# All output tiles normalised on GpSimd, and a ScalarE step moved between two squares, in a graph-attention block

### What does this kernel compute?

```
def leaky(x, a): return jnp.where(x >= 0, x, a * x)
Wh = h @ W
Whc = Wh.reshape(B, C, k, Fd)                      # k = 64
e = leaky(jnp.squeeze(Whc @ a, -1), 0.2)
blocks = ...                                       # the 64 x 64 diagonal blocks of adj
scores = jax.nn.softmax(blocks * e[..., :, None], axis=-1)
out = jnp.einsum('bcij,bcjf->bcif', scores, Whc)
y = leaky(out @ W1 + b1, 0.01)
y = leaky(y @ W2 + b2, 0.01)
y = y @ W3 + b3
z = y + out
z = (z - mu) / jnp.sqrt(var + 1e-5) * ln_g + ln_b  # mu, var over the last axis
return _layernorm(x + z)                           # without weights
```

### What was edited?

GpSimd normalises all four tiles of every group (but the last), and ScalarE none of them. One semaphore, `o_made`, stands for the two. In ScalarE's loop the layer 1 leaky step `hidden_1(n)` now comes after three of the four squares instead of after all four. After the loop the four squares stay together, and the two normalised tiles there are gone as well.

```
             def store(g):
                 if real(g) and g < LAST:
-                    wait(sync, o_pool_made, g)
-                    if g < LAST - 2:
-                        wait(sync, o_act_made, g)
+                    wait(sync, o_made, g)
...
-            def normalised(g, tiles=TG - 1):
+            def normalised(g):
                 if real(g):
                     wait(pool, nmr_made, g)
                     wait_dma(pool, stored, g - RING)
-                    for s in range(tiles):
+                    for s in range(TG):
                         last = pool.tensor_scalar(o[g % RING][:, s, :], r[g % RING][:, s, :],
                                                   rstd[(g + 1) % RING][:, 1, s:s + 1], nmr[g % RING][:, s:s + 1],
                                                   op0=ALU.mult, op1=ALU.add)
-                    last.then_inc(o_pool_made, 1)
+                    last.then_inc(o_made, 1)
...
-                    wait(dve, o_pool_made, g - RING)
-                    wait(dve, o_act_made, g - RING)
+                    wait(dve, o_made, g - RING)
...
-            def squares(g):
+            def squares(g, tiles):
                 if real(g):
                     wait(act, z_done, g)
                     wait(act, moments_copied, g - 2)
-                    for s in range(TG):
+                    for s in tiles:
                         last = S.activation(sq_junk[:, s, :], z_ps[g % 3][:, s, :], ACT.Square, scale=F ** -0.5,
                                             accum_out=moments[g % 2][:, 0, s, 1:2])
-                    last.then_inc(var1_made, 1)
+                    if s == TG - 1:
+                        last.then_inc(var1_made, 1)
...
-            def normalised(g):
-                if real(g):
-                    wait(act, nmr_made, g)
-                    wait_dma(act, stored, g - RING)
-                    s = TG - 1
-                    S.activation(o[g % RING][:, s, :], r[g % RING][:, s, :], ACT.Identity,
-                                 scale=rstd[(g + 1) % RING][:, 1, s:s + 1], bias=nmr[g % RING][:, s:s + 1]).then_inc(o_act_made, 1)
...
             for n in range(1, LAST):
                 hidden_2(n - 1)
-                normalised(n - 4)
                 sx_copy(n)
                 exponentials(n + 2)
                 leaky_e(n + 3)
-                squares(n - 1)
+                squares(n - 1, range(TG - 1))
                 hidden_1(n)
+                squares(n - 1, range(TG - 1, TG))
                 prob_copy(n + 1)
                 logs(n - 1)
                 root(n - 1)
...
-            normalised(LAST - 4)
-            squares(LAST - 1)
+            squares(LAST - 1, range(TG))
...
-            normalised(LAST - 3)
             squares_half(0)
```

More of the change, by code:

```diff
@@ L147, in program @@
         t_made, u_made, r_made, stats_made, mv_made = sem("t_made"), sem("u_made"), sem("r_made"), sem("stats_made"), sem("mv_made")
-        o_pool_made, o_act_made = sem("o_pool_made"), sem("o_act_made")
+        o_made = sem("o_made")
         o_last_made, stored_last = [sem(f"o_last_made{i}") for i in range(2)], sem("stored_last")
@@ L301, in _ @@
             normalised(LAST - 3)
-            normalised(LAST - 2, TG)
-            normalised(LAST - 1, TG)
+            normalised(LAST - 2)
+            normalised(LAST - 1)
         @block.vector
```

### What did one profiled run look like?

The page is one execution under the profiler, slowest core; times in us unless marked ns, Lnnn a source line. Parts: engine busy times, 40 slices in busy tenths (PEclk is TensorE's granted clock), DMA queues, the critical chain, the costliest instruction groups (busy, mean ns, idle before and its releaser), DMA issues.

```text
span 185.6 us, 4554 instructions
## 1 busy us (share of the span) xinstructions
PE 166.7 (90%) x1014; PEld 126.8 (68%) x1014; DVE 161.3 (87%) x990; ACT 160.3 (86%) x596; POOL 140.2 (76%) x237
## 2 busy tenths in 40 slices
PE   2849899999999999999999999999999999999500
PEld 1335667877777777778777778877777777788300
DVE  1485579999999999999999999999999999877992
ACT  2256699999999999999999999999999999989921
POOL 4233566589988888888888888898888888994331
PEclk9988999999999999999999999999999999999955
DMA  4999999778878666666666666777644111222113
GB/s 105 222 191 198 202 200 210 204 193 221 223 214 240 195 186 191 181 183 182 180 186 175 177 190 184 197 198 202 188 126 149 39 45 57 84 86 64 57 57 113
DMA packets 70091, 30.12 MB, mean 162 GB/s; under 512 B 20016, under 2 KB 70064, under 8 KB 70064
## 3 DMA queue, kind: packets, MB, share of 16 engines
q1 hardware_dynamic: 68496, 29.31, 61.5%
q10 hardware_dynamic: 1568, 0.53, 1.3%
HBM read 21.43 MB, written 8.39 MB: 161 GB/s over the span
## 4 chain that ended last, share of the span: by engine, by line
PE 81%; DVE 5%; ACT 5%; DMA 3%; POOL 2%; issue 2%; SPq 1%; DVEq 0%; ACTq 0%
PE y_ps L818 16%; PE sx_ps L806 15%; PE z_ps L834 14%; PE y_ps L813 14%; PE z_ps L828 14%; PE pt_ps L796 4%; PE z_ps L823 3%; DMA adj<-in_adj 3%; ACT sq_junk L650 1%; DVE stats L419 1%; ACT y L636 1%; POOL score L265 1%; POOL score L259 1%; POOL prob L252 1%; ACT pT L623 1%
## 5 line engine op out<-in xcount | busy, mean ns | idle before, releaser
L279 POOL TENSOR_SCALAR o<-r,rstd,nmr 128x128 f32<-128x128 f32 x95 | 41.3, 448 | 8.0 <-DVE nmr L461 5.7
L806 PEld LDWEIGHTS sx_ps<-pT,x 128*128 128x128 f32 x248 | 33.2, 195 | 15.4 <-issue 13.0
L271 POOL TENSOR_TENSOR u<-x,b_bc 128x512 f32<-128x512 f32 x32 | 40.7, 1275 | 0.0
L402 DVE SCALAR_TENSOR_TENSOR z_ps<-z_ps,rstd,g_bc 128x128 f32<-128x128 f32 x128 | 36.3, 351 | 0.2
L331 DVE CUSTOM_DVE_ANT_0 e_junk<-xe,own_ps 128x128 f32<-128x128 f32 x128 | 34.6, 278 | 1.3 <-DMA xe<-in_x 1.3
L818 PE MATMUL y_ps<-y,W_sb 128*128 128x512 f32 x62 | 34.8, 642 | 0.1
L650 ACT ACTIVATE sq_junk<-z_ps 128x128 f32<-128x128 f32 x124 | 32.5, 276 | 2.0 <-PE z_ps L834 0.7
L806 PE MATMUL sx_ps<-pT,x 128*128 128x128 f32 x248 | 33.7, 280 | 0.5 <-ACT pT L623 0.5
L259 POOL TENSOR_TENSOR score<-adj,e_lk 128x256 f32<-128x256 f32 x32 | 19.6, 613 | 19.0 <-ACT e_lk L616 14.2
L834 PEld LDWEIGHTS z_ps<-W3c,y 128*128 128x128 f32 x248 | 31.5, 191 | 3.1 <-issue 1.0
L834 PE MATMUL z_ps<-W3c,y 128*128 128x128 f32 x248 | 32.9, 275 | 0.7 <-ACT y L642 0.7
(11 more groups left out here) (99 smaller groups left out, 245.9 us busy)
## 6 DMA issues: line engine op xcount, KB each, us to landing
x<-in_x SPq DMA_DIRECT2D x32, 256.0 KB, 3.2
xe<-in_x SPq DMA_DIRECT2D x63, 128.0 KB, 3.5
out<-o SPq DMA_DIRECT2D x31, 256.0 KB, 3.1
adj<-in_adj SPq DMA_DIRECT2D x64, 64.0 KB, 2.8
out<-o SPq DMA_DIRECT2D x2, 128.0 KB, 2.3
W_sb<-in_L_gnn_W ACTq DMA_DIRECT2D x3, 64.0 KB, 3.3
xe<-in_x ACTq DMA_DIRECT2D x1, 128.0 KB, 3.9
W_sb<-in_L_gnn_W SPq DMA_DIRECT2D x1, 64.0 KB, 1.9
```

The costliest lines, as they stand in the source:

```text
L271: pool.tensor_tensor(u[g % 4][:, :, :], xt[g % RING][:, :, :], each_tile(b_bc), ALU.add).then_inc(u_made, 1)
L279: last = pool.tensor_scalar(o[g % RING][:, s, :], r[g % RING][:, s, :], rstd[(g + 1) % RING][:, 1, s:s + 1], nmr[g % RING][:, s:s + 1], op ...
L402: last = V.scalar_tensor_tensor(z, z, rstd[g % RING][:, 0, s:s + 1], g_bc[:, :], op0=ALU.mult, op1=ALU.mult)
L806: last = T.matmul(sx_ps[:, s * P:(s + 1) * P], xt[g % RING][:, s, :], pT[g % 2][:, s, :, :].rearrange("p t i -> p (t i)"), start=True, sto ...
```

### What were the times without the change?

| | |
|---|---|
| median of 3 runs | 188.62 us (186.19 to 188.66) |
| profiled execution, its own time | 187.4 us |
| span of its profile | 185.6 us |
| PE busy | 166.7 us (90%) |
| DVE busy | 161.3 us (87%) |
| ACT busy | 160.3 us (86%) |
| POOL busy | 140.2 us (76%) |
| chain that ended last | PE 81%, DVE 5%, ACT 5%, DMA 3%, POOL 2% |
| normalised tile on GpSimd, L279 | x95, 448 ns each |
| normalised tile on ScalarE, L673 | x29, 482 ns each |

### What did the forecast say?

It took ScalarE's hand-over of y1, pT and y2 to bound the 4.93 us period. Gains and losses summed to nil within 0.05 us a period, so 188.0 us, no change, range 185.3 to 190.3 us.

### Did it help?

The kernel now needs 0.97% more time.

The kernel after took 189.28 us (median of 4 runs, 188.92 to 189.93), the kernel before 188.18 us (4 runs, 186.19 to 188.66). The ratio is 1.0097, with a 95% interval of 1.0058 to 1.0135: about 1.8 us, between 1.1 and 2.5 us. The spans of the profiled executions are 187.1 and 185.6 us.

The account below looks back on a forecast made before the run.

Parts of the forecast that it names:

- the margin of 0.05 us that the sum had allowed: Steady loop: all gains and losses sum to nil within 0.05 us a period, 1.5 us over 30 periods.
- That y1 would start 0.15 us earlier, pT and the root 0.10 us later, and the layer 2 product earlier: ScalarE's loop: y1 at about 101.71 instead of 101.86, pT 102.53, root 103.65 instead of 103.55; layer 2 product a little earlier.
- That y2 would stay in its place: ScalarE's loop, after the root: overlap of about 0.1 us keeps y2 at 103.79 and the period at 4.93 us.
- its strongest way to a loss: Layer 3 product 0.10 us later in each of 30 periods, GpSimd's queue as much again: about 193 us; slower by over 2%, 8%.
- GpSimd's queue: GpSimd's full queue in the loop, within the slower case: adds as much again as the layer 3 product's 0.10 us a period.
- That GpSimd could take the tile: GpSimd's loop: the added 0.448 us tile fits idle time of 0.45 us before the score product and about 0.1 before the shift.
- That taking the tile off ScalarE returns little: ScalarE, before the sx copy: 0.48 us of normalising leaves, but the copy then waits for its product; returns 0.1 us at most.
- That the tail returns 0.3 us: After the loop: may return 0.3 us, since one normalised tile leaves ScalarE just before the last squares.

### Why was the prediction wrong?

The prediction was 188.0 us with no change. The time of 189.28 us lies inside its range of 185.3 to 190.3 us, but the loss of 1.0% (0.6 to 1.35%) is clear of noise, so "no change" was wrong. The loss per period, 0.048 us, even lies within the margin of 0.05 us that the sum had allowed; what failed is the step that put the middle of the sum at nothing.

**The main cause** is the order of ScalarE's steps: with the fourth square behind y1, y2 comes later and the next layer 3 product waits for it. The loop closes through one chain: layer 1 product, y1 (its leaky step), fourth square, pT (the copy of the transposed probabilities), logarithm, root (the exponential that follows it), y2 (layer 2's leaky step), layer 3 product, next layer 1 product. In the kernel after its pieces are 1.06 + 0.58 + 0.25 + 0.78 + 0.34 + 0.23 us to y2's start, then 0.69 for y2, 0.05 to the weight load and 1.00 to the next layer 1 product: 4.98 us. In the kernel before, where all four squares stand ahead of y1, they are 1.22 + 0.57 + 0.79 + 0.33 + 0.24 us to y2's start, then 0.69, 0.05 and 1.05 us: 4.94 us from these rounded rows, 4.93 us as the mean of 29 periods. With the new order alone, and the fourth tile still on ScalarE, the period was 4.99 us and the kernel took 188.77 us against 187.20 us for the kernel before, a ratio of 1.0085 (1.0069 to 1.0101). With GpSimd's part alone (it normalises all four tiles, and all four squares stay ahead of y1) the period was 4.94 us.

The step of the kernel before between its pT and its root, the logarithm:

```profile
103.22 0.30 ACT L659 ACTIVATE lnv<-moments,eps 128x8 f32<-128x8 f32 x1
```

**That y1 would start 0.15 us earlier, pT and the root 0.10 us later, and the layer 2 product earlier: right.** Counted from the start of the layer 1 product, y1 came after 1.06 us (1.22 before), pT after 1.89 (1.79 before) and the root after 3.01 (2.91 before). A step can't start before its product ends: the moved square took 0.25 us out from ahead of y1, but 0.10 us of it turned into idle time between the third square and y1, while all of it was added behind. With two squares moved behind y1, y1 could gain nothing more, and the period grew by a further 0.25 us, to 5.23.

The layer 2 product did gain by the earlier y1. Its two matmuls take 1.12 us in the record of the kernel before and with GpSimd's part alone, where they start 0.05 to 0.06 us after y1's end, and 1.02 us in the kernel after. But the attention product, which needs pT, went from 1.05 to 1.09 us and the layer 3 product, which needs y2, from 1.05 to 1.16 us. TensorE lost one wait of 0.10 us and took up 0.15 us of others, and the difference is the 0.05 us of the period. With the fourth square moved once more, behind pT, the attention product was back at 1.05 us and the period still 4.99 us, so of the two it is the wait for y2 that sets the pace. The layer 2 product with GpSimd's part alone:

```profile
103.05 1.12 PE L805 MATMUL y_ps<-y,W_sb 128*128 128x512 f32 x2
```

**That y2 would stay in its place: this step failed.** The prediction saw y2 start 0.24 us after the root, took it that the two could overlap by about 0.1 us, and so let a root that is 0.10 us later leave y2 where it was, 0.14 us behind it. With pT directly ahead of the logarithm, as in both kernels, there was no such overlap. y2 started 0.24 us after the root's start before and 0.23 us after it in the kernel after, although the layer 2 product had by then been done for 0.25 us. So the root's 0.10 us passed on to y2 (3.24 us after the layer 1 product's start, 3.15 before). Behind y2 0.04 to 0.05 us of slack took up a part, and the rest, 0.048 us (4.980 less 4.932), was added to each period. Over 29 periods that makes 1.4 us; the start was 0.2 us shorter and the tail 0.3 us longer, which gives the 1.5 us between the two spans. The prediction had named this mechanism as its strongest way to a loss, with 0.10 us in each period, twice what came, and as much again for GpSimd's queue, of which nothing came. (Its sum of 0.20 us over 30 periods is 6 us: 193 us only from the 187.4 us of the profiled execution, and 194.6 us from the median of 188.62 us.)

The Trainium skill, "ScalarE: Activation LUTs", section "What ACT_TABLE_LOAD costs", says that back-to-back activations overlap by about 93 ns. The traces agree for some pairs only: in the kernel before, y2 and the normalised tile behind it overlap by 0.11 us (103.79 + 0.69 against 104.37), but the root and y2 do not overlap (103.55 + 0.21 against 103.79).

```profile
104.37 0.48 ACT L673 ACTIVATE o<-r,nmr,rstd 128x128 f32<-128x128 f32 x1
```

**That GpSimd could take the tile: right.** Its idle time before the score product went from 0.45 to 0.25 us, its idle time before the shift from about 0.1 us to nothing, and a tile cost the same 448 ns. No slower work of VectorE is seen either: its scaling of z took 352 ns each (351 before) and its row statistics 279 ns (278). The Trainium skill, "GPSIMD Engine Reference", section "1. Specifications", says that GpSimd shares its SBUF interfaces with VectorE, with contention when a VectorE instruction is in a 2-port perf mode or has two SBUF inputs. These rows show no cost of sharing; the first reads `z` from PSUM and the second has one input, so they do not test the case of two SBUF inputs.

**That taking the tile off ScalarE returns little: right.** The tile stood after y2 and ahead of the copy of the attention result (sx), which has to wait for its product anyway; with GpSimd's part alone that copy idles 0.19 us for it. In the kernel before, the period was 4.93 us both in the first iterations, which normalise nothing, and later.

**That the tail returns 0.3 us: wrong.** From the end of the last but one group's layer 3 product to the end it is 15.8 us in the kernel before (169.81 of 185.6) and 16.1 us after (171.00 of 187.1). The new part is a pause on VectorE near the end. The kernel after, then the kernel before:

```profile
176.69 0.15 DVE L433 COPY own_ps<-moments 128x8 f32<-128x8 f32 x1
177.32 0.17 DVE L440 SCALAR_TENSOR_TENSOR own_ps<-own_ps,y 128x4 f32<-128x4 f32 x1 [0.47 <-DVE own_ps L433]
```

```profile
175.52 0.15 DVE L436 COPY own_ps<-moments 128x8 f32<-128x8 f32 x1
175.78 0.17 DVE L443 SCALAR_TENSOR_TENSOR own_ps<-own_ps,y 128x4 f32<-128x4 f32 x1
```

The two instructions start 0.63 us apart, and 0.26 us in the kernel before. The same 0.47 us of idle time stands in the three other kernels that have the single semaphore for `o`, and the kernel with the order alone, which keeps both semaphores, lacks it. It accounts for 0.3 to 0.4 us of the 0.8 us that GpSimd's part alone lost (188.03 against 187.20 us). Its cause is open. No engine's work ended late before it, and VectorE's program is shorter by one wait an iteration in each of these kernels. Each of the four moves 20 packets on one of its instruction queues, q14, and the two without the pause 19. But the packet that stands near the pause comes 0.4 to 1.2 us after its end (between 178.25 and 178.5 us in the kernel after, where the pause ends at 177.32), so the traces do not show that the pause is code loading.

### What carries over to other kernels?

Moving independent work from ahead of a dependent step to behind it gains no more than the time by which that step's input was already waiting, and everything behind it in that engine's order comes later by its whole length less that gain. In the kernels measured here, moving one square of 0.25 us behind y1 gained 0.15 us ahead of y1 and cost 0.10 us on the branch that closes the loop; moving a second one gained nothing and cost the whole 0.25 us. Follow the chain from the product over the engine's steps to the next product, and add it up before moving anything. Where the rows show two releasers ending within 0.05 us of each other, as the root (103.76) and the layer 2 product (103.74) did ahead of y2 in the kernel before, do not count on slack between them. Take the distance of that very pair from the trace, not the overlap of another pair.

### What did the runs show of the hardware?

- The same pair of ScalarE instructions overlapped in one kernel and not in the others. Of the six kernels profiled, y2 started 0.23 to 0.24 us after the root, without overlap, in the five in which pT stood directly ahead of the logarithm, and 0.11 us after it in the one in which a square stood there. The product that y2 needs had ended 0.27 us before the root's start in one of the five (102.55 against 102.82, with two squares behind y1), so a late product does not explain it. pT and the logarithm behind it do not overlap either (103.00 + 0.76 against 103.78). The cause is open.
- TensorE shows as busy for 60.00 of 60 us in the middle of the loop in both kernels, at a granted clock of 1.00, while one needs 4.93 and the other 4.98 us a period. The waits show only in the weight loads (0.23 us for y2 in each period) and in the recorded times of the products: 1.16 us in place of 1.05 for layer 3 where y2 is late, 1.12 in place of 1.02 for layer 2 where y1 is late.
